# An adaLN block on eight cores: attention values in four column tiles, expert slots by matmuls with one-hot rows, 56 weight copies

**Trace summary.** One profiled execution on the slowest core, in us unless ns is written; L12 is line 12 of the kernel. 1 busy time (PEld: TensorE's weight loads), 2 busy tenths in 40 slices (PEclk: granted clock), 3 DMA queues, 4 the chain that ended last, 5 costly groups with the idle time before them and its releaser, 6 DMA issues.

```text
span 1431.0 us, 25407 instructions; the slowest of 8 cores (1419.0 to 1431.0 us)
## 1 busy us (share of the span) xinstructions
PE 1334.3 (93%) x8936; PEld 774.5 (54%) x8936; DVE 580.4 (41%) x958; ACT 521.1 (36%) x763; POOL 393.9 (28%) x552
## 2 busy tenths in 40 slices
PE   4699999999998788699897999999999999999998
PEld 4344555555554344345475567566576576455853
DVE  5673766667634666223231232232232232232223
ACT  3677888888889345111111102012011011010210
POOL 2662222322222254511121131131131221232121
PEclk9999999999999999899999999999999999999999
DMA  9996687689899998686987998997998988996893
GB/s 294 248 134 123 148 168 158 147 162 164 116 121 127 212 262 281 194 156 135 217 136 162 167 183 177 174 185 159 194 180 169 196 181 154 190 305 175 149 207 128
DMA packets 90649, 255.38 MB, mean 178 GB/s; under 512 B 34640, under 2 KB 34656, under 8 KB 89696
## 3 DMA queue, kind: packets, MB, share of 16 engines
q0 software_dynamic: 41680, 161.54, 64.6%
q1 hardware_dynamic: 46544, 88.02, 21.3%
q10 hardware_dynamic: 2304, 4.20, 0.8%
HBM read 342.56 MB, written 60.87 MB: 282 GB/s over the span
## 4 chain that ended last, share of the span: by engine, by line
PE 76%; DMA 9%; issue 5%; ACT 4%; DVE 3%; another core or an unknown queue 1%; POOL 1%; SPq 0%; ACTq 0%; DVEq 0%; POOLq 0%
PE S L820 36%; PE ut L865 9%; PE z L865 9%; PE ut L705 7%; PE ut L601 6%; PE S L621 4%; DMA xw<-x 3%; PE S L680 3%; ACT PT L1035 2%; DMA wf<-wmod 2%; PE z L680 2%; DMA ring<-wbf 1%; DMA y<-xw 1%; DMA y<-XR,il_s 1%
## 5 line engine op out<-in xcount | busy, mean ns | idle before, releaser
L1069 ACT ACTIVATE sil<-S 128x384 f32<-128x384 f32 (+2 forms) x240 | 109.5, 456 | 685.8 <-PE S L820 659.7
L820 PE MATMUL S<-XgT,ring 128*128 128x384 bf16 x2048 | 336.0, 327 | 7.6 <-DVE act L1317 7.3
L1317 DVE TENSOR_TENSOR act<-sil,S 128x384 bf16<-128x384 f32 (+2 forms) x240 | 122.3, 510 | 420.5 <-PE S L820 401.8
L820 PEld LDWEIGHTS S<-XgT,ring 128*128 128x128 bf16 x2048 | 200.8, 98 | 141.2 <-issue 10.3
L820 PE MATMUL S<-Hb,shw 128*128 128x256 bf16 (+1 forms) x1792 | 227.4, 289 | 11.2 <-DVE act L1317 11.2
L820 PEld LDWEIGHTS S<-Hb,shw 128*128 128x128 bf16 x1792 | 174.8, 98 | 61.3 <-issue 15.1
L345 POOL DMA_DIRECT2D ring<-wrt x156 | 83.9, 541 | 372.6 <-PE S L820 337.5
L1035 ACT ACTIVATE PT<-S 128x1024 bf16<-128x1024 f32 x168 | 168.1, 1023 | 26.5 <-PE S L680 18.6
L705 PE MATMUL ut<-PT,Vb 128*128 128x256 bf16 (+1 forms) x1152 | 158.2, 267 | 5.7 <-DVE st L1198 1.5
L705 PEld LDWEIGHTS ut<-PT,Vb 128*128 128x128 bf16 x1152 | 100.8, 97 | 72.3 <-issue 44.4
L601 PE MATMUL ut<-Hb,wqk 128*128 128x512 bf16 x512 | 130.6, 379 | 1.1
(11 more groups left out here) (118 smaller groups left out, 1281.2 us busy)
## 6 DMA issues: line engine op xcount, KB each, us to landing
ring<-wrt POOLq DMA_DIRECT2D x156, 512.0 KB, 11.1
wbf<-wrt POOLq DMA_DIRECT2D x36, 512.0 KB, 11.4
ring<-wbf POOLq DMA_DIRECT2D x36, 512.0 KB, 6.5
wm<-wmod SPq DMA_DIRECT2D x32, 512.0 KB, 7.6
wf<-wmod SPq DMA_DIRECT2D x16, 512.0 KB, 11.2
xt<-x SPq DMA_DIRECT2D x16, 512.0 KB, 8.3
wsb<-wsh POOLq DMA_DIRECT2D x16, 512.0 KB, 11.8
xw<-x SPq DMA_DIRECT2D x16, 512.0 KB, 9.9
```

Of the source, the lines that this page charges most:

```text
L820: mm = e.matmul(out, w[:, m * 1024 + dc * 128: m * 1024 + (dc + 1) * 128], rhs, start=(dc == 0), stop=(dc == DC - 1), skip_group_check=True)
L1069: e.activation(sil[q % 2][:, 0:n], S2[q % 2][:, 0:n], AF.Silu).then_inc(a_sl, 1)
L1317: e.tensor_mul(act[:, o:o + n], sil[q % 2][:, 0:n], S2[q % 2][:, 512:512 + n]).then_inc(v_act, 1)
```

**Old kernel.**

- time, median of 3 runs: 1444.6 us (1434.1 to 1446.68)
- profiled execution: time, span of its slowest core: 1432.67 us, 1431.0 us
- spans of the 8 cores: 1419.0 to 1431.0 us
- TensorE matmuls busy: 1334.3 us (93%)
- VectorE busy: 580.4 us (41%)
- ScalarE busy: 521.1 us (36%)
- DMA, mean over the span: 178 GB/s
- PE idle in 470 to 560 us (output projection, second norm): some 20 us
- the 16 scatters of slots, first to last issue: 581.35 to 600.79 us

**Task.**

```python
mod = (silu(c) @ wmod).reshape(8, 6, 1, -1)        # sa, ca, ga, sb, cb, gb
ga, gb = clamp_away_from_zero(ga), clamp_away_from_zero(gb)   # |.| >= 0.25
h = layernorm(x) * (1 + ca) + sa                   # x: (8, 2048, 1024)
# attention, 16 heads of 64, causal
scores = k . q  (masked to q >= p);  attn = softmax(scores / 8)
x = x + ga * (W_O @ concat_heads(v . attn))
h = layernorm(x) * (1 + cb) + sb
# shared SwiGLU (1024 -> 2048 -> 1024) plus one routed expert of 8 per token
top_id = argmax(h @ gate_w);  score = sigmoid(max(h @ gate_w))
routed = expert[top_id](h * score);  shared = swiglu(h)
x = x + gb * (shared + routed)
```

**Patch.** The value matmuls are cut in column tiles of 32: four tiles write four groups of 32 partitions, and the softmax sums of both key blocks are made by four matmuls of their own, so a step has 12 value matmuls in place of 4. They run two pairs of steps behind the scores, with eight PT buffers in place of four. The order of work on VectorE in attention is rearranged to fit. The scatter to HBM and its reading back are gone: VectorE makes one-hot rows, 16 matmuls put token number and score into slots, and VectorE turns the result into indices. 56 units are copied instead of 52; the loads of four units of the shared expert's weights move out of the second norm's first tiles, and the scaling of expert 2's rows moves behind the first eight products of expert 1.

```diff
 NXT = 7
-NSHA = 8
...
-COPIED = [(_e, _r) for _e, _a, _b in [(0, 20, 24), (6, 0, 24), (7, 16, 24)]
...
+NSHB = len(SH_COPIED)
+COPIED = [(_e, _r) for _e, _a, _b in [(0, 16, 24), (6, 0, 24), (7, 16, 24)]
...
-           for _p in ((6, 14, 22, 30) if _f < 5 else
-                      (3, 8, 13, 18, 23, 28, 33) if _f == 5 else
-                      (2, 6, 10, 14, 18, 22, 26, 30))]
+           for _p in ((6, 14, 22, 30) if _f == 0 else
+                      (5, 12, 18, 24, 31) if _f < 5 else
+                      (2, 6, 10, 14, 18, 22, 26, 30) if _f == 5 else
+                      (1, 5, 9, 13, 17, 21, 25, 29, 33) if _f == 6 else
+                      (1, 5, 9, 13, 17, 21))]
...
+    PT += [at(f"PT{4 + i}", [128, 1024], BF16, o) for i, o in enumerate(
+        (RC + 192, RC + 192 + 2 * KB, R8, R8 + 2 * KB))]
...
-                    if n == DC * (CB + 1) + 4:
-                        spread(2, CB, cb_bc)
...
+                e.wait_ge(p_pv, NST)
+                spread(2, CB, cb_bc)
...
+                    if k + 5 == NB:
+                        e.wait_ge(d_cs, 16 * NSHB)
+                        e.wait_ge(p_pv, NST)
+                        for u in range(4, 8):
+                            load_sh(e, u)
...
-                e.wait_ge(d_cs, 16 * NSHB)
                 e.wait_ge(p_wo, NB)
-                for u in range(NSHA, 20):
-                    load_sh(e, u)
-                for i in range(4):
-                    e.wait_ge(st_xw[i], 16 * (NB // 4))
-                e.wait_ge(a_nx, 2 * NB)
-                for u in range(20, NUN):
+                for u in range(8, 20):
                     load_sh(e, u)
                 e.wait_ge(v_rt, ROUTER_OPS)
                 load_y(0, 0)
                 load_y(1, 1)
-                e.wait_ge(d_sc, 16 * NB)
-                e.dma_start(il[:], il_h.ap().rearrange("(p b) w -> p (b w)",
-                                                       p=128)
-                            ).then_inc(d_il, 16)
...
-                        for h in range(2):
-                            mm = e.matmul(
-                                zb[:, 256 * h + c:256 * h + 256],
-                                Vb[:, o + 64 * h:o + 64 * h + 128],
-                                PT[i % 4][:, 512 * h + 256 * b:
+                        for q in range(4):
+                            h, half = q % 2, q // 2
+                            e.matmul(
+                                zb[32 * q:32 * q + 32, c:256],
+                                Vb[:, o + 128 * h + 32 * half:
+                                   o + 128 * h + 32 * half + 32],
+                                PT[i % 8][:, 512 * h + 256 * b:
                                           512 * h + 256 * b + 256 - c],
-                                start=(s == 0 and b == 0 and h == 0),
+                                start=(s == 0 and b == 0),
                                 stop=(s == ch and b == 1),
                                 skip_group_check=True)
+                    o = fc * NB * VW
+                    if ch == 0:
+                        for q in range(2, 4):
+                            e.matmul(
+                                zb[32 * q:32 * q + 32, 256:384], zer[:],
+                                PT[i % 8][:, 0:128], start=False, stop=True,
+                                skip_group_check=True)
+                    for q in range(4):
+                        b, h = q // 2, q % 2
+                        c = 128 if s == ch and b else 0
+                        mm = e.matmul(
+                            zb[32 * q:32 * q + 32, 256 + c:512],
+                            Vb[:, o + 64:o + 96],
+                            PT[i % 8][:, 512 * h + 256 * b:
+                                      512 * h + 256 * b + 256 - c],
+                            start=False, stop=(s == ch),
+                            skip_group_check=True)
                     mm.then_inc(p_pv, 1)
...
-                    opens = i > 0 and STEPS[i - 1][2] == 0
+                    opens = i >= 2 and STEPS[i - 2][2] == 0
+                    if filled and not opens:
+                        unit(u, dcs)
+                    if i >= 4:
+                        values(i - 3)
                     if filled and opens:
                         unit(u, dcs)
-                    if i:
-                        values(i - 1)
-                    if filled and not opens:
-                        unit(u, dcs)
+                    if i >= 2:
+                        values(i - 2)
+                for i in range(NST - 3, NST):
                     values(i)
-                values(NST - 1)
...
+                def find_slots():
+                    e.wait_ge(v_oh, ONE_HOTS)
+                    n = 5 * E8 * NSC
+                    for t in range(NB):
+                        mm = e.matmul(z2[:, 0:n],
+                                      ohp[:, t * 128:(t + 1) * 128],
+                                      vals[:, t * n:(t + 1) * n],
+                                      start=(t == 0), stop=(t == NB - 1),
+                                      skip_group_check=True)
+                    mm.then_inc(p_slot, 1)
...
+                    if ic == NEARLY + 4:
+                        find_slots()
...
-                    if i >= 4:
-                        e.wait_ge(p_pv, i - 3)
+                    if i >= 8:
+                        e.wait_ge(p_pv, i - 7)
                     if s < ch:
-                        e.activation(PT[i % 4][:], SLOT[i % 3][:], AF.Exp
+                        e.activation(PT[i % 8][:], SLOT[i % 3][:], AF.Exp
...
+                        e.wait_ge(v_sum, 3 * g + 2)
+                        e.tensor_add(rec[g % 2][:], rec[g % 2][:],
+                                     st[g % 2][:, 512:1024]
+                                     ).then_inc(v_sum, 1)
                 def scale_z(g):
                     fc, qc = g // NTC, g % NTC
                     s = slice(qc * 512, (qc + 1) * 512)
                     e.wait_ge(a_rz, g + 1)
-                    e.tensor_mul(z_fl[fc][0:64, s], st[g % 2][0:64, 0:512],
-                                 rec[g % 2][0:64, :])
-                    e.tensor_mul(z_fl[fc][64:128, s],
-                                 st[g % 2][64:128, 512:1024],
-                                 rec[g % 2][64:128, :]).then_inc(v_zn, 1)
+                    e.tensor_mul(z_fl[fc][:, s], st[g % 2][:, 0:512],
+                                 rec[g % 2][:]).then_inc(v_zn, 1)
...
+                def one_hot(dst, num, t0, t1, row):
+                    n = row.shape[-1]
+                    e.tensor_tensor(
+                        dst[:, t0 * n:t1 * n].rearrange("p (t n) -> p t n",
+                                                        n=n),
+                        num[:, t0:t1].unsqueeze(2)
+                        .broadcast_to([128, t1 - t0, n]),
+                        row.unsqueeze(1).broadcast_to([128, t1 - t0, n]),
+                        ALU.is_equal).then_inc(v_oh, 1)
+                e.wait_ge(v_rt, 19)
+                e.wait_ge(g_h, 2 * NB)
+                one_hot(ohs, slf, 0, NB, iota[:, 128:128 + E8 * NSC])
+                products("s", 0, [NEARLY])
+                e.wait_ge(v_oh, 1)
+                n = E8 * NSC
+                for hf in range(2):
+                    t = slice(hf * NB // 2, (hf + 1) * NB // 2)
+                    shape = [128, NB // 2, 5, n]
+                    e.tensor_tensor(
+                        vals[:].rearrange("p (t k b) -> p t k b", k=5, b=n)
+                        [:, t],
+                        ohs[:].rearrange("p (t b) -> p t b", b=n)[:, t]
+                        .unsqueeze(2).broadcast_to(shape),
+                        val[:, t].unsqueeze(3).broadcast_to(shape),
+                        ALU.mult).then_inc(v_oh, 1)
+                products("s", 0, [NEARLY + 1])
+                e.wait_ge(v_rt, 20)
+                one_hot(ohp, rkt, 0, 6, iota[:, 0:128])
+                one_hot(ohp, rkt, 6, 11, iota[:, 0:128])
+                products("s", 0, [NEARLY + 2])
+                one_hot(ohp, rkt, 11, NB, iota[:, 0:128])
+                products("s", 0, [NEARLY + 3, NEARLY + 4])
...
+                e.wait_ge(p_slot, 1)
+                e.tensor_copy(eqw[:, 0:5 * n], z2[:, 0:5 * n]
+                              ).then_inc(v_rt, 1)
...
+                e.tensor_scalar_max(idi[:], idf, 0.0).then_inc(v_rt, 1)
+                e.tensor_scalar_min(rowi[:], idf, float(S - 1)
+                                    ).then_inc(v_rt, 1)
...
-                        products("s", ex, range(0, 6))
+                        products("s", ex, range(0, 2))
                         if ex == 1:
                             put_y("e", 0, NSC - 1)
-                        products("s", ex, range(6, IC))
-                        if ex + 1 < E8:
+                        products("s", ex, range(2, IC))
+                        if 1 < ex < E8 - 1:
                             scale_rows(ex + 1)
```

(131 more changed lines are left out.)

77 lines of the change are left out of this document (36 added, 41 removed).

**Estimate beforehand.** TensorE was taken to bound nearly every stage, with ScalarE close behind in attention. 1444.6 - 15 - 11 - 6 - 5 - 8 + 3 = 1402.6 us; the forecast was 1402 us, range 1378 to 1428.

**After the run.** Run time went down by 1.0%.

| | before | after |
|---|---|---|
| time, median (range) | 1441.97 us (1434.1 to 1446.68, 4 runs) | 1426.06 us (1423.31 to 1427.48) |
| ratio after to before, 95% interval | | 0.9899 (0.9851 to 0.9946) |
| profiled execution: time, span of its slowest core | 1432.67 us, 1431.0 us | 1427.48 us, 1425.9 us |
| PE, VectorE, ScalarE busy | 1334.3, 580.4, 521.1 us | 1319.6, 578.7, 522.3 us |
| matmuls | 8,936 | 11,272 |

The account below looks back on a forecast made before the run.

Parts of the forecast that it names:

- the strongest way to slower: Attention's value matmuls: column tiles run one after the other, 1.28 us a step instead of 0.55, some 210 us more, near 1620 us.
- The rival of a cost by instruction: Attention's value matmuls: 43 ns per short matmul, 0.52 us for 12, so attention gains nothing, near 1418 us.
- Attention, -15 us: Value matmuls as column tiles: 427 to 320 ns a step, some 30 us over 288 steps, half taken.
- the denser copies, forecast at 2 us: Attention: four more background copies, where DMA is near full, give back 2 us.
- The second norm, -8 us: Second norm waits on x blocks, 8.8 us by the records; fewer casting loads in it give -8 us.
- The slots, -11 us: TensorE's 11.2 us stall on VectorE's products, under the 16 scatters, goes without scatters: -11 us.
- Expert 2's rows and expert 0's weights, -6 and -5 us: Experts: scaling expert 2's rows moves behind other products, -6 us; four of expert 0's down weights become bf16 copies, -5 us.

**Why the prediction was wrong.**

The prediction was 1402 us (1378 to 1428); the kernel took 1426.06 us, near the upper edge of the range, and 16 us were gained of 42. That the time still lies in the range is luck: the stages behind attention gained 43.7 us in the mean of the cores, where the terms for them made 29. Main cause: attention, forecast 15 us shorter, became 30.6 us longer (346.9 to 377.5 us, mean of the cores), and took back most of the 43.7 us that the other stages gained. What made it longer were the background copies of weights: with the same program and the copies cut to an eighth of their bytes, attention took 348.0 us. They did it in two ways. TensorE's instructions, 43 packets in attention instead of 25, came late beside them, with pauses of 23.3 us that fell to 0.1 us with the small copies. And the copies, made denser by the change, delayed weights that VectorE needs and TensorE waits behind. Put back one after the other, whole value matmuls brought attention from 377.5 to 364.4 us, and the 52 copies at their old places brought it on to 349.5 us.

- **Whether column tiles run side by side.** The prediction took it as likely and called their running one after the other the strongest way to slower. They do run side by side: 12 tiled matmuls in 0.34 us against 4 whole ones in 0.45 to 0.53 us. The rival of a cost by instruction, 43 ns a matmul, falls too: it would give 0.52 us a step. Its 1418 us came nearest to the measured time, but by luck.
- **Attention, -15 us: the step that failed.** It was 30 us saved on the matmuls, of which half was taken. The saving on the matmuls was right (about 0.1 us a step), but four things stood against it. First, the supply of instructions. 12 matmuls with their weights in place of 4 brought 43 packets of 16 KB instead of 25, and some came late. This was shown twice: in the kernel before, whole value matmuls cut in three pieces brought pauses of 10.3 us and attention at 365.8 us without any tile; with tiles but small copies there were none. The mechanism was not in the sum at all, although the profile before shows the instruction queue (77 packets) and a DMA share of 0.98 near the end of attention. The Trainium skill, page "DMA: Bandwidth & Descriptors", section "Queues, rings and completion order", has each DMA engine take turns between queues at whole packets. No run here shows the order of packets on one engine. What the traces show is that the copies move in 32 KB packets (896 of them for 56 copies), and that with an eighth of their bytes the instruction packets are on time.
- Second, **the clock at the pauses.** It was in no term. With most of the longer pauses of TensorE the granted clock fell to 0.50, in sum for 24.3 us of attention against 1.7 us before, where work takes up to twice its time. That is at most 12 us of the 30.6 (an estimate). Long waits for VectorE did the same: with whole values and 56 copies a wait of 8.8 us went with 10.2 us at half clock.
- Third, **the room on the other engines.** The prediction read from ScalarE's 43.7 of 50 us that 6.3 us in 50 were free. Undisturbed, a head pair took 43.6 us after and 43.2 us before: nothing of the saving came through. With whole values in the new order it took 43.6 us as well, so there the tiles cost no pace and gained none. Against the saving stand the change of the array's shape behind a projection (0.97 us instead of 0.86 us to the next values) and TensorE's waits for VectorE's copies of Q and K (15.4 us with small copies) and for ScalarE (9.5 us). With one of two passes on the softmax sums left out on ScalarE, attention fell by a further 11.0 us. A busy share under 1 is no room where the engines wait for each other in turn.
- Fourth, **the denser copies, forecast at 2 us.** With whole values and 56 copies attention took 364.4 us, and with whole values and the 52 copies at the places of before 349.5 us. They cost 15 us of attention there, by delaying the weights for VectorE's side work (waits of 25.2 us against 1.6 us, on the slowest core of each), behind which TensorE waits. In the stages behind it they gave 13.6 us back, so that over the whole kernel they cost 1.3 us in the mean of the cores, and 8 us by the medians of the times (1423.43 against 1415.16 us). Beside them the pauses were longer too: with tiles and 43 packets but the 52 copies and the order of before they were 9.8 us and not 23.3 us.
- **The second norm, -8 us.** Measured -21.4 us. On the slowest cores the waits for x blocks fell from 8.8 us to none, and waits of 9.3 us for GpSimd's part of the norm, which the forecast left out, fell to 2.2 us. Not all of it can be put down to the loads. With whole values and the 52 copies the stage took 75.7 us, 10.3 us less than before; the 56 copies, of which the last is issued 16 to 17 us ahead of the end of attention instead of 7.5 us, brought it to 67.7 us, and the tiles to 64.6 us. With the tiles alone, where no load had moved, it was 7.7 us shorter than before, so the parts do not simply add up. That a longer attention leaves the DMA less to catch up behind it is a guess that no run tested.
- **The slots, -11 us.** The stall of 11.2 us under the 16 scatters is gone. In every kernel with scatters the stage with the router and the shared expert was longer on one half of the chip: on cores 0 to 3 before, 95.0 against 85.3 us, and on cores 4 to 7 with the tiles alone, 96.8 against 83.2 us. After it is 83.1 us on cores 0 to 3, 11.9 us shorter, and 83.9 us on cores 4 to 7, 1.4 us shorter. So the term was right for the cores that have the stall, and half of it for the mean of all.
- **Expert 2's rows and expert 0's weights, -6 and -5 us.** The wait of 7.3 us on VectorE's products is gone, and the waits for down weights fell from 7.1 us (6.0 of them for weights that were not copied) to 2.8 us, with 1.6 us of new ones for other weights, on the slowest core of each. The experts' stage is 10.1 us shorter on cores 0 to 3; the 15.6 us in the mean of all hold the lower clock of cores 4 to 7 before. With the tiles alone, which touch nothing there, it was 7 us shorter on cores 0 to 3, and with the matmuls in three pieces 2 us longer. So how much of the 10 us the two terms brought is not shown.

What stays open: each stage time is from one execution of a kernel, and three of the kernels ran once. The tiled kernel with the 52 copies of before was not tried, so the tiles' loss under lighter copies in the changed order is not known. The time at half clock was read and not varied by itself. Nor was it shown whether instruction packets wait on the DMA engines themselves or on the memory behind them.

**What to carry to other kernels.**

Before matmuls are cut into more and smaller ones, count instructions, not columns alone: here some 260 of them were one more packet that has to come by DMA, beside whatever runs in the background. Look on the page of the profile at the instruction queue beside the DMA share; a wait for "issue" of some us in the middle of a group of matmuls, behind an instruction packet, was this in attention here. Price a stall with the granted clock behind it. And where TensorE and ScalarE are both near 0.9 busy and hand work to each other and to VectorE, a saving on one of them should be forecast near zero until a run with the next engine relieved shows otherwise. The fastest of the kernels here had its value matmuls whole and the 52 copies, with the rest of the change: it took 1413.16 to 1418.34 us, 1.8% less than before (ratio 0.9820, 0.9741 to 0.9898).

**What the runs showed of the hardware.**

- TensorE pauses for instructions: up to 4.3 us at once on the slowest core, 23.3 us in 377.5 us of attention with 43 packets of 16 KB and the DMA share at 0.8 to 1.0 in windows of 50 us; 0.1 us with the share at 0.2 to 0.5; 1.6 us with 25 packets and the share at 0.7 to 1.0.
- With pauses of TensorE of 2.4 to 4.3 us its granted clock fell to 0.50 (1.2 GHz) on the slowest core, for 20.5 us of attention in all, and four projection matmuls took 1.82 us there instead of 0.97 us.
- With 16 indirect scatters, the stage over them was 10 to 14 us longer on the cores of one half of the chip than on the others, once on cores 0 to 3 and twice on cores 4 to 7.
- Four column tiles of 128x32 run side by side: 12 matmuls of 256 columns in 0.34 us from start to start at a granted clock of 1.00, which is 2.4 GHz.
- A change from the 128x128 shape to 128x32 tiles cost about 0.1 us (0.97 us against 0.86 to 0.87 us for four projection matmuls until the next group starts).
